# Last attention step of a transformer layer: order of maxima and P*V, and the query halves of the last softmax sums interleaved

## The diff under test

In the last step the maxima are turned ahead of the last part of the step before, as in the others. The last P*V goes in two pairs of heads, the first once the first pair's exponentials are there, and both skip products come behind it. ScalarE takes over from GpSimd the rounding of one half of the weights `w_out`. VectorE inverts the last sums in two halves, in one order with the turning, spreading and multiplying of both.

```diff
--- before.py
+++ after.py
@@ -358,16 +358,17 @@
                                                 probs[step % 2][:, j, m, :], start=(m == 0), stop=(m == TT - 1))
                 last.then_inc(pv_done, 1)
 
-            def last_probs_v():
+            def last_probs_v(pair):
 
                 a, e = divmod(STEPS - 1, 2)
-                pe.wait_ge(exp_done, 2 * STEPS)
+                pe.wait_ge(exp_done, 2 * STEPS - 1 + pair)
                 for t in range(TT):
                     for m in range(TT):
-                        for j in range(BLOCKS):
+                        for j in PAIRS[pair]:
                             last = nc.tensor.matmul(bank[LAST_O_BANK[t]][rows(j), e, half(t)], v_aug[:, m, e, BLOCKS * a + j, :],
                                                     probs[(STEPS - 1) % 2][:, j, m, half(t)], start=(m == 0), stop=(m == TT - 1))
-                    last.then_inc(pv_done, 1)
+                    if pair == 1:
+                        last.then_inc(pv_done, 1)
 
             def skip(t):
 
@@ -474,10 +475,8 @@
             for step in range(STEPS):
                 nxt = BLOCKS * (step + 1)
                 more = step + 1 < STEPS
-                if step == STEPS - 1:
-                    finish_scores_t(step - 1, 1)
                 turn_maxima(step)
-                if 0 < step < STEPS - 1:
+                if step > 0:
                     finish_scores_t(step - 1, 1)
                 scores_and_scores_t(nxt + 1 if more else None, nxt + 2 if more else None, step, 0)
                 if step == 0:
@@ -492,11 +491,12 @@
                 scores_and_scores_t(None, nxt + BLOCKS if step + 2 < STEPS else None, step, 1)
             finish_scores_t(STEPS - 1, 1)
             probs_v(STEPS - 2)
-            pe.wait_ge(eps_placed, 1)
-            skip(0)
-            last_probs_v()
-            pe.wait_ge(eps_placed, 2)
-            skip(1)
+            last_probs_v(0)
+            last_probs_v(1)
+            for t in range(TT):
+
+                pe.wait_ge(eps_placed, t + 1)
+                skip(t)
             pe.wait_ge(wo_loaded, 16)
             for t in range(TT):
                 out_proj(0, t)
@@ -605,6 +605,7 @@
             exps(3, 1)
             parts(1)
             odd_part()
+            split_hi(OUT, 1)
             for t in range(TT):
                 act.wait_ge(wo_done, t + 1)
                 square(1, t, x1_bank(t))
@@ -670,11 +671,12 @@
                 src = bank[LAST_O_BANK[t]][:, 1, cols] if t is not None else bank[O_BANKS[2 * a + e]][:, e, :]
                 nc.vector.transpose(turned_o[a][e][:, cols], src).then_inc(sums_turned, 1)
 
-            def invert(a, e, turned):
+            def invert(a, e, turned, t=None):
 
                 dve.wait_ge(sums_turned, turned)
-                column = turned_o[a][e][:, :].rearrange("p (c r) -> p c r", r=BLOCK)[:, :, DH * (1 - e):DH * (1 - e) + 1]
-                nc.vector.reciprocal(inv_cols[:, a, :, e:e + 1], column).then_inc(inverted, 1)
+                blocks = slice(None) if t is None else slice(P // BLOCK * t, P // BLOCK * (t + 1))
+                column = turned_o[a][e][:, :].rearrange("p (c r) -> p c r", r=BLOCK)[:, blocks, DH * (1 - e):DH * (1 - e) + 1]
+                nc.vector.reciprocal(inv_cols[:, a, blocks, e:e + 1], column).then_inc(inverted, 1)
 
             def spread_back(a, t):
                 blocks = slice(P // BLOCK * t, P // BLOCK * (t + 1))
@@ -736,15 +738,18 @@
             dve.wait_ge(pv_done, STEPS - 1)
             turn_sums(1, 0, None)
             invert(1, 0, 3)
-            for t in range(TT):
-                dve.wait_ge(pv_done, STEPS + t)
-                turn_sums(1, 1, t)
-            invert(1, 1, 3 + TT)
+            dve.wait_ge(pv_done, STEPS)
+            turn_sums(1, 1, 0)
+            invert(1, 1, ODD_TURNED, 0)
+            dve.wait_ge(pv_done, STEPS + 1)
+            turn_sums(1, 1, 1)
             dve.wait_ge(inverted, 4)
-            for t in range(TT):
-                spread_back(1, t)
-            for t in range(TT):
-                normalise(1, t)
+            spread_back(1, 0)
+            invert(1, 1, ODD_TURNED + 1, 1)
+            normalise(1, 0)
+            dve.wait_ge(inverted, 5)
+            spread_back(1, 1)
+            normalise(1, 1)
             for t in range(TT):
 
                 dve.wait_ge(squared[1][t], 1)
@@ -848,10 +853,8 @@
                     place_minus_row(a, e)
             split_lo(GATE)
             split_lo(HID)
-            for part in range(2):
-                cols = slice(1024 * part, 1024 * part + 1024)
-                pool.wait_ge(ffn_loaded[OUT], 16)
-                nc.gpsimd.tensor_copy(ffn_hi[OUT][:, cols], ffn_raw[OUT][:, cols]).then_inc(ffn_hi_done[OUT], 1)
+            pool.wait_ge(ffn_loaded[OUT], 16)
+            nc.gpsimd.tensor_copy(ffn_hi[OUT][:, 0:1024], ffn_raw[OUT][:, 0:1024]).then_inc(ffn_hi_done[OUT], 1)
             finish_first_half()
             for t in range(TT):
                 invert_rms(1, t, t + 1)
```

## The program it belongs to

```python
# per batch element: x is 256 x 256, 16 heads of 16, hidden 1024
def _tc_rmsnorm(x, t, gw, gb, bw, bb):
    g = (t @ gw.T + gb)[:, None, :]
    b = (t @ bw.T + bb)[:, None, :]
    inv_rms = jax.lax.rsqrt(jnp.mean(x * x, axis=-1, keepdims=True) + EPS)
    return g * x * inv_rms + b

def _attention(x, Wq, Wk, Wv, Wo):
    q, k, v = ((x @ W.T).reshape(B, L, H, dh) for W in (Wq, Wk, Wv))
    attn = jnp.einsum('blhd,bmhd->bhlm', q, k) / sqrt(dh)
    p = jax.nn.softmax(attn, axis=-1)
    return jnp.einsum('bhlm,bmhd->blhd', p, v).reshape(B, L, D) @ Wo.T

def _swiglu(x, gate_w, hid_w, out_w):
    return jax.nn.silu(x @ gate_w.T) * (x @ hid_w.T) @ out_w.T

x1 = x + _attention(_tc_rmsnorm(x, t, ...1), Wq, Wk, Wv, Wo)
y = x + x1 + _swiglu(_tc_rmsnorm(x1, t, ...2), gate_w, hid_w, out_w)
```

## Baseline

| what | value |
|---|---|
| time, median of 3 runs | 60.42 us (60.34 to 60.56) |
| time of the profiled execution | 60.31 us |
| span of its slowest core | 58.7 us |
| spans of all cores | 57.8 to 58.7 us |
| granted TensorE clock, all cores | 1.000 (2.4 GHz) |
| PE busy | 53.3 us (91%) |
| DVE busy | 33.2 us (57%) |
| ACT busy | 28.0 us (48%) |
| POOL busy | 34.2 us (58%) |

### Its profile

One profiled execution on the slowest core, in us unless ns is written; L12 is line 12 of the kernel. 1 busy time (PEld: TensorE's weight loads), 2 busy tenths in 40 slices (PEclk: granted clock), 3 DMA queues, 4 the chain that ended last, 5 costly groups with the idle time before them and its releaser, 6 DMA issues.

```text
span 58.7 us, 1441 instructions; the slowest of 8 cores (57.8 to 58.7 us)
## 1 busy us (share of the span) xinstructions
PE 53.3 (91%) x455; PEld 42.9 (73%) x455; DVE 33.2 (57%) x81; ACT 28.0 (48%) x59; POOL 34.2 (58%) x48
## 2 busy tenths in 40 slices
PE   2999979999999989989799979989999999999920
PEld 1777858666676946946675847869999999999900
DVE  0923430697875893890898574483099745236330
ACT  0943035772499588975688506397224202201000
POOL 3104000399999999999992144302969999950000
DMA  0493920099058700199700000000000000000022
GB/s 0 128 191 116 289 109 0 0 262 436 17 89 324 296 17 6 39 313 378 267 3 0 0 0 0 0 11 0 6 0 0 0 0 0 0 11 0 0 86 93
DMA packets 1815, 5.11 MB, mean 87 GB/s; under 512 B 208, under 2 KB 848, under 8 KB 1424
## 3 DMA queue, kind: packets, MB, share of 16 engines
q1 hardware_dynamic: 1664, 4.89, 27.0%
q10 hardware_dynamic: 144, 0.13, 0.7%
HBM read 4.76 MB, written 0.26 MB: 86 GB/s over the span
## 4 chain that ended last, share of the span: by engine, by line
PE 83%; DVE 6%; issue 3%; ACT 2%; DVEq 0%; ACTq 0%
PE bank L387 13%; PE bank L225 12%; PE bank L275 7%; PE bank L250 7%; PE bank L421 6%; PE bank L394 6%; PE bank L308 5%; PE bank L357 5%; PE bank L257 4%; PE bank L337 4%; PE bank L424 3%; DVE maxima L657 2%; PE bank L288 2%; PE bank L368 2%; PE bank L378 2%
## 5 line engine op out<-in xcount | busy, mean ns | idle before, releaser
L657 DVE TENSOR_REDUCE maxima<-bank 128x2 f32<-128x512 f32 x16 | 10.5, 688 | 3.5 <-PE bank L275 3.2
L558 ACT ACTIVATE probs<-bank 128x512 f32<-128x512 f32 x16 | 8.5, 595 | 2.3 <-PE bank L337 2.0
L813 POOL TENSOR_TENSOR ffn_lo<-ffn_raw,ffn_hi 128x2048 fp32r<-128x2048 f32 x2 | 9.1, 4568 | 0.0
L225 PE MATMUL bank<-const-bfloat16-1.0 128*128 128x256 bf16 x43 | 8.0, 360 | 1.1 <-PEq L870 1.1
L387 PE MATMUL bank<-h_hi,ffn_hi 128*128 128x256 f32 x32 | 8.2, 282 | 0.3 <-ACT h_hi L616 0.3
L387 PE MATMUL bank<-h_hi,ffn_lo 128*128 128x256 f32 x32 | 8.1, 280 | 0.0
L820 POOL TENSOR_TENSOR ffn_lo<-ffn_raw,ffn_hi 128x256 fp32r<-128x256 f32 x8 | 5.8, 737 | 3.6 <-DVE h_lo L762 3.6
L624 ACT ACTIVATE silu<-bank 128x256 f32<-128x256 f32 x8 | 3.1, 384 | 9.3 <-PE bank L394 9.3
L225 PEld LDWEIGHTS bank<-const-bfloat16-1.0 128*128 128x128 bf16 x43 | 5.4, 130 | 2.8 <-issue 1.1
L770 DVE TENSOR_TENSOR act_hi<-bank,silu 128x256 fp32r<-128x256 f32 x8 | 3.4, 419 | 6.8 <-ACT silu L624 6.8
L387 PEld LDWEIGHTS bank<-h_hi,ffn_hi 128*128 128x128 f32 x32 | 6.0, 188 | 0.5 <-issue 0.5
(11 more groups left out here) (90 smaller groups left out, 110.2 us busy)
## 6 DMA issues: line engine op xcount, KB each, us to landing
ffn_raw<-w_gate SPq DMA_DIRECT2D x1, 1024.0 KB, 6.1
ffn_raw<-w_hid SPq DMA_DIRECT2D x1, 1024.0 KB, 7.1
ffn_raw<-w_out SPq DMA_DIRECT2D x1, 1024.0 KB, 6.1
wqk_sb<-w_qk SPq DMA_DIRECT2D x2, 256.0 KB, 5.5
wv_sb<-w_v SPq DMA_DIRECT2D x1, 256.0 KB, 5.7
wo_sb<-w_o SPq DMA_DIRECT2D x1, 256.0 KB, 7.2
y<-y_sb SPq DMA_DIRECT2D x2, 128.0 KB, 1.7
const_sb<-consts SPq DMA_DIRECT2D x1, 169.5 KB, 2.8
```

What stands on the lines that cost most here:

```text
L225: nc.tensor.matmul(bank[free_bank][:, 1, :], ones_k, ones_n, start=True, stop=True)
L558: e = nc.scalar.activation(probs[step % 2][:, j, :, :], bank[T_BANK[2 * pair + i]][:, :, :], ACT.Exp, scale=DH ** -0.5)
L657: nc.vector.reduce_max(maxima[e][:, :, j, SHIFT_ROW[e]:SHIFT_ROW[e] + 1], bank[S_BANK[n]][:, :, :], AX.X) \
L813: nc.gpsimd.tensor_tensor(ffn_lo[w][:, :], ffn_raw[w][:, :], ffn_hi[w][:, :].bitcast(F32), ALU.subtract) \
```

## On the chip

Slower: a run takes 0.54% more time than it did.

The changed kernel takes 60.80 us (median of 18 runs) against 60.43 us for the kernel before, measured beside it (18 runs); the ratio is 1.0054, 95% interval 1.0041 to 1.0067. One of the 18 runs of the changed kernel took 65.84 us, with two cores at a lower granted clock (0.849), and single runs of other kernels did the same; the comparisons leave them out, so a ratio is not quite the quotient of two medians. The time is at the upper end of the predicted range, and the kernel is slower by some 0.35 us (0.33 by the ratio, 0.37 by the medians), where no change was forecast.

A forecast was written before the change was run, and what follows sets the result against it. Bound by a cross-engine chain (last exponentials, P*V, VectorE's sums, projection), TensorE nearly full; earlier exponentials and 0.85 us more P*V against TensorE's waits leave the projection's end near 35.8 us: no change, 60.45 us, range 59.9 to 60.8.

The forecast's parts named there:

- VectorE's interleaved order: VectorE's last sums: interleaving makes the first half ready near 34.5 us, but TensorE reaches it no sooner.
- The first pair of the last exponentials: Last step, maxima turned earlier: TensorE's 0.37 us wait for the shift goes; this pair may start 0.3 to 0.4 us sooner.
- The second pair: Second pair of the last exponentials: the last exponentials end near 31.4 us instead of 31.67.
- the exponentials of the step before: Exponentials of the step before the last, 1.09 us from 27.70: start some 0.4 us later.
- The last pair's scores: Second pair's transposed scores on TensorE: need the banks those exponentials read, so stay near 29.3 us.
- P*V of step 2: P*V of the last step but one, on TensorE: still ends near 31.2 us.
- A pair of heads: Last P*V: a pair fills two of four 32-partition groups; its 16 instructions take about 0.85 us, not 0.43.
- TensorE's waits: About 0.3 us before the last P*V, 0.3 before the projection, 0.1 of product changes, against 0.85 us more work.
- Two skips and four projections: TensorE after the last P*V: 12 instructions of 0.22 us, ending near 35.8 us, where they end now.
- ScalarE's added rounding: ScalarE's extra rounding: about 1.05 us, just fits ahead of the squares.
- The strongest other way: Two groups keep four's rate, P*V ends at 32.3 us, projection 0.5 us sooner, time 59.9 us; chance of faster 0.33.

## Review

### Why the prediction stayed in its range, and where it failed

The change made the kernel slower, 60.80 us against 60.43, where no change was forecast. The main cause is VectorE's interleaved order of the last sums. With that order put back to the old one and everything else of the change kept, the kernel took 60.53 us, 1.0011 times the kernel before (0.9989 to 1.0034), against 1.0054 (1.0041 to 1.0067) for the whole change; the interleaved order alone, put into the kernel before, took 1.0084 times its time (1.0058 to 1.0110). In the traces the order moves the start of the feed-forward layer by 0.28 us in either kernel. Points in time are counted below from the start of the last score instruction in the traces (25.36 us on the profiled core of the kernel before), unless said otherwise.

How it costs, by the traces: the order makes the sums of the first 128 queries ready early, but their multiplication needs a sum that GpSimd makes, and waits 0.36 us for it. When it starts (34.35 us from the span's start on the profiled core), GpSimd has just begun its second addition (34.32), and the multiplication takes 0.57 us instead of 0.30. It ends at 9.30 us instead of 9.19, so even the first half came later. The spread of the second half's inverses stands behind it in VectorE's order, so the second multiplication starts at 9.69 us instead of 9.15, and TensorE's last projection at 10.13 instead of 9.85. With the second spread moved ahead of the first multiplication the second one started at 9.26 and the feed-forward layer at 13.61 instead of 13.80: by the traces 0.19 of the 0.28 us are the place of that spread. The other 0.09 go with GpSimd's second addition, which ends 0.10 us later than before (9.15 against 9.05): what it adds waits for VectorE's turning of the second half's sums, and the first half's inversion now stands ahead of that. In both kernels the first multiplication ends 0.15 us after that addition. The timed runs (1.0055, 1.0033 to 1.0077, with the spread moved) did not show the gain of 0.19, so this division is shown in the traces and not in the time.

Point by point:

- VectorE's interleaved order was to make the first half ready near 34.5 us of the span (9.1 by this count), with no gain, as TensorE reaches it no sooner; it was given no cost. This is the step that failed. It looked at the first half alone, which was ready at 9.30. TensorE did reach it no sooner (9.44 us, before 9.34), but the projection ends with the second half, and the second half's multiplication started 0.54 us later. The parts were there to read: GpSimd's additions in the trace of before, and the order of VectorE's instructions in the diff. The prediction never wrote down when the second multiplication would start.
- The first pair of the last exponentials was to start 0.3 to 0.4 us sooner once the maxima are turned earlier. It did, by 0.37 us (3.88 against 4.25).
- The second pair was to follow, and the last exponentials to end 0.3 us sooner, near 31.4 us of the span (6.0 by this count). They ended 0.05 us later (6.37 against 6.32). Turning the maxima between the score products put the exponentials of the step before back by 0.56 us (from 2.35 to 2.91), not 0.4. The last pair's scores, which need the banks they free, were to stay where they were and started 0.24 us later (4.14 against 3.90), and P*V of step 2 (the last but one), which was to stay too, 0.31 us later (5.05 against 4.74). This step failed as well, by the size of one delay. Alone, with the maxima turned earlier as the only edit, it cost 0.24 us in the trace, and the kernel took 60.83 us (ratio 1.0065, 1.0039 to 1.0092); what the time shows beyond the trace is open.
- A pair of heads was to take 0.85 us for its 16 instructions, as it fills two of the four groups of 32 output partitions. That held: the first pair's instructions in one group start 0.109 us apart, eight of them. But to set 0.85 us of more work against TensorE's waits was the wrong sum. What counts is how long the groups are busy after the last exponential, and a group of the last pair has eight instructions to run then in both kernels: the second pair uses the other two groups and started (6.51 us) while the first was still running (its last start at 6.72), and its last instruction started at 7.30 us against 7.27. The two pairs together took 1.64 us. In the prediction's own terms, 0.85 us against waits of 0.7 would have been 0.15 us more, where it wrote that the projection ends where it ended. The Trainium skill, page TensorEngine Tiling (Array Packing), section Tiling Modes, says that tiles work independently and can execute in parallel; this trace agrees, with chains of 0.109 us an instruction running past each other.
- Two skips and four projections were to end where they ended. They did, with VectorE's old order: the feed-forward layer then started at 13.52 us, before at 13.50. ScalarE's added rounding was to take 1.05 us and fit ahead of the squares. It took 1.05 us, and ScalarE then waited 0.72 us for the projection.
- The strongest other way was a gain of 0.5 us if two groups kept the rate of four. They didn't (0.109 us an instruction in each group, whether two groups or four are in use), and no gain came. What did come, a later second half, was not named as a rival.

So the time of 60.80 us is within the range of 59.9 to 60.8, at its edge, and the forecast of no change was missed by a little. That it was so near is in part luck: on TensorE two errors of opposite sign cancelled (a gain of 0.3 us at the exponentials and a cost of 0.85 us in P*V, neither of which moved the end), and what was left over was VectorE's order, which had been given nothing.

### What to carry to other kernels

When work on two halves is interleaved, write down when the second half is ready, not the first: the consumer ends with the second. An instruction that waits for another engine is better not put ahead of one that could run in that wait (shown here in the traces, not in the timed runs). A split of products by their groups of output partitions did not shorten what follows the last input, since each group had as many instructions after it as before; here it only helped to move another product out of the way.

### What the runs showed of the hardware that I had not expected

- VectorE's multiplication of two SBUF tensors was held while GpSimd added two SBUF tensors: 0.57 us beside the addition, 0.29 us with the addition kept away from it. In the traces it ended 0.15 us after GpSimd's end (34.923 against 34.775 in the changed kernel), and did so in the kernel before too (34.545 against 34.398), where it started late enough to take 0.31 us all the same. The Trainium skill, page SBUF — State Buffer, section Who interferes with whom, states that a VectorE instruction with two SBUF inputs contends with a GpSimd instruction that reads SBUF; the kernel with the addition held back agrees with it.
- Instructions of one group of 32 output partitions, 128 fp32 columns each, start some 0.11 us apart whether the other groups work or not: 32 instructions over four groups started within 0.81 us, over two and then two groups within 1.37 us (the second two began when their exponentials were there).
- Turning the maxima amid score products that use 64 rows of the array delayed the exponentials behind it by 0.56 us, though the two turning instructions start only 0.17 us apart. The products before and after start 0.22 us (27.05 to 27.27) and 0.37 us (27.27 to 27.64) from its start, against 0.12 us between the same score products before the change (26.79 to 26.91).
